# First chunk in its own order, last chunk's integers in two banks, new stage orders

### What is the reference?

```python
x = x + tanh(g_xattn) * xattn(layernorm(x), ctx, ctx, mask)
x = x + tanh(g_ffn) * ffn(layernorm(x))

# xattn: q, k, v = projections with bias; 16 heads of 8
scores = where(mask == 0, -1e9, einsum('bhqd,bhkd->bhqk', q, k) / sqrt(8))
out = einsum('bhqk,bhkd->bhqd', softmax(scores), v) @ w_o.T + b_o

# ffn: bitlinear(128 -> 512), exact gelu, bitlinear(512 -> 128)
def bitlinear(x, w, b):
    xn = rmsnorm(x)
    xq = round(xn * s).clip(-128, 127) / s     # s = 127 / max|xn| of the token
    wq = round(w * t).clip(-1, 1) / t          # t = 1 / mean|w|
    return xq @ wq.T + b
```

### What was edited?

Setup: Pool clears the tiles of one slot before the first chunk and those of the two others after chunk 1 is normalised; only rows 96 to 127 of `q_s` are cleared; VectorE clears two of the three `k_s`. The weights wq, wk, wv and wo have semaphores of their own and are transposed into other PSUM banks. Small loads and w1, w2 are issued on ScalarE's queue. The first chunk's stages stand ahead of the lists on all engines, k before q, and the ternary weights are made before the transposes of chunk 1's context. For the last chunk `hidden_T` and `down` alternate between two banks (`y_ps`, `o_ps`). All five lists are new.

```diff
+            def clear(i):
+                pool.wait_ge(ident_set, 3)
+                pool.wait_ge(q_zero, i + 1)
+                if i > 0:
+                    pool.wait_ge(xn_ready, 2 * PAIRS)
+                after(pool, v_zero, i, 1, 0)
+                nc.gpsimd.memset(q_s[i][MASK_ROW:P, :, :].bitcast(F32), 0.0).then_inc(q_zero, 1)
+                pool.wait_ge(q_zero, i + 2)
+                nc.gpsimd.memset(v_w[i][:, :], 0.0).then_inc(v_zero, 1)
...
+            root_norm(0)
+            normalise(0)
+            k_parts(0)
+            root_norm(1)
+            q_parts(0)
+            normalise(1)
+            clear(1)
+            clear(2)
+            pool.wait_ge(v_zero, V_SLOTS)
+            nc.gpsimd.memset(k_s[2][:, :, :, :].bitcast(F32), 0.0).then_inc(k_left, 1)
...
             def step(i):
-                order = ((hidden_integers, 3, 1), (root_norm, 8), (hidden_integers, 3, 2), (token_integers, 4),
-                         (q_parts, 7), (base_out, 4), (hidden_integers, 3, 3), (normalise, 8), (k_parts, 7),
-                         (centre, 5), (root_hidden, 4), (root_token, 5), (hidden_integers, 4, 0))
+                order = ((root_token, 2), (root_hidden, 1), (centre, 2), (hidden_integers, 1, 0),
+                         (hidden_integers, 1, 1), (token_integers, 2), (hidden_integers, 1, 2),
+                         (hidden_integers, 1, 3), (q_parts, 5), (k_parts, 5), (normalise, 6), (root_norm, 7),
+                         (base_out, 2))
...
+            sp.dma_start(mask_b[:, :], mask.rearrange("b x y s -> b (x y s)")).then_inc(mask_in, 16)
+            load_ctx(0)
+            sp.dma_start(w_raw[:, 1, :], wk).then_inc(w_in[0], 16)
             load_x(0)
...
+            sp.wait_ge(mask_set, 16)
+            keep_rows(0)
+            for n in range(3):
+                mask_to_memory(n)
+            load_x(1)
+            load_x(2)
+            constant_rows(0)
+            mask_rows(0)
+            load_ctx(1)
+            keep_rows(1)
+            spread_k(0)
+            spread_q(0)
+            out_bias_rows()
+            bias_rows()
...
             def hidden_T(c, j):
...
-                after(pe, y_ready, c, PAIRS, j)
+                after(pe, y_ready, c, PAIRS, j - 1 if c == CH - 1 and j > 0 else j)
+                to = qT_pss[lane(c, j)]
...
             def step(i):
-                order = ((scores_max, 0, 1, 0), (in_transposes, -2), (down, -3, 1), (scores_max, 0, 1, 1),
-                         (att_transposes, -1), (scores_max, 0, 2, 0), (hidden, -2, 0), (scores_max, 0, 2, 1),
-                         (hidden_T, -3, 2), (scores_max, 0, 3, 0), (scores_max, 0, 3, 1), (hidden, -2, 1),
-                         (project_out, -1), (down, -3, 2), (max_transposes, 0), (hidden, -2, 2), (hidden, -2, 3),
-                         (hidden_T, -3, 3), (x_transposes, 2), (project_q, 2), (ctx_transposes, 2), (scores, 0, 0),
-                         (scores, 0, 1), (down, -3, 3), (project_k, 2), (scores, 0, 2), (scores, 0, 3),
-                         (values, 0, 0), (scores, 0, 4), (hidden_T, -2, 0), (project_v, 2), (scores, 0, 5),
-                         (down, -2, 0), (values, 0, 1), (hidden_T, -2, 1), (scores, 0, 6), (scores, 0, 7),
-                         (values, 0, 2), (scores_max, 1, 0, 0), (scores_max, 1, 0, 1), (values, 0, 3))
+                order = ((scores, 1, 5), (values, 1, 1), (hidden_T, -1, 1), (scores, 1, 6), (in_transposes, 0),
+                         (scores, 1, 7), (down, -1, 1), (values, 1, 2), (values, 1, 3), (hidden, 0, 0),
+                         (scores_max, 2, 0, 0), (scores_max, 2, 0, 1), (att_transposes, 1), (scores_max, 2, 1, 0),
+                         (scores_max, 2, 1, 1), (hidden_T, -1, 2), (scores_max, 2, 2, 0), (hidden, 0, 1),
+                         (scores_max, 2, 2, 1), (hidden, 0, 2), (scores_max, 2, 3, 0), (scores_max, 2, 3, 1),
+                         (project_out, 1), (hidden, 0, 3), (down, -1, 2), (max_transposes, 2), (x_transposes, 4),
+                         (project_q, 4), (ctx_transposes, 4), (hidden_T, -1, 3), (scores, 2, 0), (project_k, 4),
+                         (scores, 2, 1), (down, -1, 3), (project_v, 4), (scores, 2, 2), (scores, 2, 3),
+                         (hidden_T, 0, 0), (values, 2, 0), (scores, 2, 4), (down, 0, 0))
...
             pace(step)
+            hidden_T(CH - 1, 0)
+            for j in range(1, PAIRS):
+                hidden_T(CH - 1, j)
+                down(CH - 1, j - 1)
+            down(CH - 1, PAIRS - 1)
```

More of the change, by code:

```diff
@@ L185, in flamingo_kernel @@
         qT_ps = y_ps[:, 0:256].bitcast(BF16)
-        qT_int = y_ps[:, 0:256].bitcast(I16)
+        qT_pss = [ps[:, 0:256].bitcast(BF16) for ps in (y_ps, o_ps)]
+        qT_ints = [ps[:, 0:256].bitcast(I16) for ps in (y_ps, o_ps)]
+        y_outs = [ps[:, 320:448] for ps in (y_ps, o_ps)]
         in_ps = b_ps[:, 0:320].bitcast(BF16)
-        y_out = y_ps[:, 320:448]
         sum_ps = y_ps[:, 448:450]
         bias_ps = y_ps[:, 320:448]
+        s_flat = [ps[:, :, :, :].rearrange("p n b k -> p (n b k)") for ps in s_ps]
+        raw_T = (s_flat[0][:, 0:P], o_ps[:, 0:P], s_flat[1][:, 0:P], s_flat[1][:, P:2 * P])
         attT_ps = t_ps[0][:, :, :].rearrange("p n q -> p (n q)")
@@ L194, in flamingo_kernel @@
         maxT_ps = s_ps[0][:, :, :, :].rearrange("p n b k -> p (n b k)")[0:MAX_COLS, 0:TOK // 2].bitcast(BF16)
+        w_in = [sem(f"w_in{i}") for i in range(3)]
+        bias_in = sem("bias_in")
+        mask_in = sem("mask_in")
         weights_in = sem("weights_in")
-        rows_set = sem("rows_set")
+        rows_set = [sem(f"rows_set{i}") for i in range(SPREADS)]
+        bias_set = sem("bias_set")
         mask_set = sem("mask_set")
@@ L209, in flamingo_kernel @@
         ident_set = sem("ident_set")
-        tiles_0 = sem("tiles_0")
+        q_zero = sem("q_zero")
+        v_zero = sem("v_zero")
+        v_ones = sem("v_ones")
+        k_zero = sem("k_zero")
+        k_left = sem("k_left")
+        b1_zero = sem("b1_zero")
+        ones_set = sem("ones_set")
+        scale_0 = sem("scale_0")
+        setup_m = sem("setup_m")
         setup_v = sem("setup_v")
@@ L279, in flamingo_kernel @@
         y_ready = sem("y_ready")
+        W_READY = 7
         LN2_STEPS = 2 * PAIRS + 4
         HS_STEPS = PAIRS + 3
-        SETUP_DMAS = 15
+        SETUP_DMAS = 7
         SCALE_STEPS = 5
-        ROWS_DMAS = 9
+        ROWS_DMAS = 3
         BO_DMAS = 3
@@ L291, in pace, with lane @@
                 step(i)
+        def lane(c, j):
+            return j % 2 if c == CH - 1 else 0
         def after(eng, semaphore, c, per, n):
@@ L315, in load_ctx, with constant_rows, mask_to_memory, out_bias_rows @@
                 sp.dma_start(ctx_t[c % 2][:, :, :], ctx_v[c]).then_inc(ctx_in[c % 2], 16)
+            def constant_rows(i):
+                sp.wait_ge(k_zero, min(i + 1, SPREADS - 1))
+                if i == SPREADS - 1:
+                    sp.wait_ge(k_left, 1)
+                sp.wait_ge(q_zero, i + 2)
+                done = rows_set[i]
+                sp.dma_start(q_s[i][MASK_ROW:MASK_ROW + 3, :, :],
+                             one_rows[:, :].unsqueeze(1).to_broadcast([3, HP, TOK])).then_inc(done, 16)
+                for b in range(2):
+                    row = MAX_ROW + 3 * b
+                    sp.dma_start(k_s[i][row:row + 3, b, :, :],
+                                 one_rows[:, :].unsqueeze(1).to_broadcast([3, HP, TOK])).then_inc(done, 16)
+            def mask_to_memory(n):
+                sp.wait_ge(setup_m, 4 - n)
+                sp.dma_start(mask_rows_d[n, :].rearrange("(b s) -> b s", s=S), mask_p[:, n, :]).then_inc(mask_set, 16)
+            def out_bias_rows():
+                sp.wait_ge(setup_v, 5)
+                for n in range(3):
+                    sp.dma_start(bo_rows[n:n + 1, :].rearrange("p (j d) -> p j d", j=PAIRS),
+                                 bias_p[0:1, n, HID:HID + P].unsqueeze(1).to_broadcast([1, PAIRS, P]))\
+                      .then_inc(bias_set, 16)
+            def bias_rows():
+                sp.wait_ge(b1_zero, 1)
+                sp.wait_ge(setup_v, 9)
+                for n, (_, part) in enumerate(BIAS_TERMS):
+                    sp.dma_start(b1_rows[n:P:BIAS_ROWS, :], bias_p[0:P // BIAS_ROWS, part, 0:HID])\
+                      .then_inc(bias_set, 16)
             def keep_rows(c):
-                if c == 0:
-                    constant_rows()
-                    sp.wait_ge(mask_set, 16 * 4)
                 after(sp, k_ready, c - 2, 1, 1)
@@ L325, in mask_rows @@
             def mask_rows(c):
+                if c == 0:
+                    sp.wait_ge(mask_set, 16 * 4)
+                elif c < SPREADS:
+                    constant_rows(c)
                 after(sp, t_done, c - SPREADS, BATCHES, BATCHES)
@@ L359, in store @@
                 sp.dma_start(out_v[c], y_t[c % 2][:, :, :]).then_inc(y_stored[c % 2], 16)
```

(158 more changed lines are left out.)

71 lines of the change are left out of this document (18 added, 53 removed).

### What did one profiled run look like?

How to read it: one execution, slowest core, us unless ns; L and a number is a source line. 1 busy time by engine, 2 the same in 40 slices (tenths; PEclk the granted TensorE clock), 3 DMA queues, 4 the chain that set the end, 5 groups by cost and what they waited for, 6 DMA issues and landing times.

```text
span 502.2 us, 17236 instructions
## 1 busy us (share of the span) xinstructions
PE 374.9 (75%) x6832; PEld 267.4 (53%) x6832; DVE 331.2 (66%) x1053; ACT 297.5 (59%) x543; POOL 325.2 (65%) x481
## 2 busy tenths in 40 slices
PE   0164487768879778989897979798688896969353
PEld 0032256645757465747474748474657474848222
DVE  7542635648587838785878787868286969493731
ACT  1012032538686748776868696867577778485551
POOL 9458325564959684978796979795848676524621
PEclk9998568988999889979999999997899999698755
DMA  4427949494658574673666764685556645400001
GB/s 91 103 68 110 122 78 127 70 119 70 105 80 132 79 126 66 115 109 96 111 117 92 124 99 125 88 133 79 86 78 94 96 73 90 64 6 26 21 0 42
DMA packets 60490, 44.06 MB, mean 88 GB/s; under 512 B 5899, under 2 KB 60155, under 8 KB 60411
## 3 DMA queue, kind: packets, MB, share of 16 engines
q1 hardware_dynamic: 60411, 42.97, 54.0%
HBM read 12.49 MB, written 4.26 MB: 33 GB/s over the span
## 4 chain that ended last, share of the span: by engine, by line
PE 54%; DVE 13%; ACT 11%; issue 9%; POOL 7%; DMA 3%; SPq 1%; ACTq 0%; POOLq 0%; DVEq 0%
PE o_ps L490 14%; PE t_ps L475 7%; PE s_ps L458 6%; DVE row_max L938 6%; PE a_ps L530 4%; ACT hid L690 3%; PE a_ps L541 3%; PE y_ps L501 3%; PE y_ps L508 2%; ACT probs L625 2%; ACT L625 2%; PE a_ps L517 2%; POOL q_s L720 2%; DMA q_s<-maxT 2%; PE t_ps L550 2%
## 5 line engine op out<-in xcount | busy, mean ns | idle before, releaser
L938 DVE TENSOR_REDUCE row_max<-s_ps 128x8 f32<-128x512 f32 x128 | 83.0, 686 | 44.0 <-PE s_ps L458 42.5
L625 ACT ACTIVATE probs<-t_ps 128x512 f32<-128x512 f32 x128 | 71.1, 599 | 25.4 <-PE t_ps L475 25.1
L490 PE MATMUL o_ps<-v_w,probs 128*64 128x48 f32 x2048 | 78.9, 232 | 7.0 <-issue 6.2
L490 PEld LDWEIGHTS o_ps<-v_w,probs 128*64 128x64 f32 x2048 | 71.7, 147 | 10.3 <-issue 7.0
L782 POOL TENSOR_SCALAR centred<-x,minus_mean 128x128 f32<-128x128 f32 x64 | 22.9, 372 | 78.8 <-DVE minus_mean L984 78.8
L475 PE MATMUL t_ps<-q_s,k_s 128*64 128x64 bf16 x2048 | 53.1, 205 | 15.8 <-ACT probs L625 9.5
L458 PE MATMUL s_ps<-k_s,q_s 122*64 122x128 bf16 x1024 | 53.1, 235 | 14.6 <-issue 8.9
L475 PEld LDWEIGHTS t_ps<-q_s,k_s 128*64 128x64 bf16 x2048 | 44.3, 120 | 35.0 <-ACT probs L625 23.7
L775 POOL TENSOR_SCALAR hq_f<-hid,hs 128x512 f32<-128x512 f32 x64 | 44.2, 693 | 22.0 <-PE y_ps L501 19.1
L676 ACT ACTIVATE hqT<-y_ps 128x512 bf16<-128x512 int16 x64 | 37.9, 592 | 24.7 <-PE y_ps L501 24.7
L458 PEld LDWEIGHTS s_ps<-k_s,q_s 122*64 122x64 bf16 x1024 | 35.9, 117 | 28.1 <-issue 12.8
(11 more groups left out here) (139 smaller groups left out, 860.7 us busy)
## 6 DMA issues: line engine op xcount, KB each, us to landing
q_s<-q_p SPq DMA_DIRECT2D x96, 128.0 KB, 4.6
k_s<-k_p SPq DMA_DIRECT2D x192, 64.0 KB
x_t<-in_x SPq DMA_DIRECT2D x16, 256.0 KB, 6.4
ctx_t<-in_ctx SPq DMA_DIRECT2D x16, 256.0 KB, 6.4
out<-y_t SPq DMA_DIRECT2D x16, 256.0 KB, 5.8
keep<-mask_rows_d SPq DMA_DIRECT2D x16, 128.0 KB, 4.7
k_s<-mask_rows_d SPq DMA_DIRECT2D x16, 48.0 KB
q_s<-maxT SPq DMA_DIRECT2D x16, 48.0 KB
```

The costliest lines, as they stand in the source:

```text
L490: last = nc.tensor.matmul(o_ps[b * S:(b + 1) * S, at:at + VN], probs[j % 2][:, b, hp, :], v_w[c % V_SLOTS][:, first:first + VN], start=Tru ...
L625: nc.scalar.activation(probs[(u // 2) % 2][:, u % 2, :, :], t_ps[u % 2][:, :, :], ACT.Exp)\
L938: nc.vector.tensor_reduce(row_max[:, j, :, heads].rearrange("p i n -> p n i"), s_ps[f][:, :, :, :], AX.X, ALU.max).then_inc(s_maxed, 1)
```

### What were the times without the change?

| what | us |
|---|---|
| median of 3 runs | 497.24 (495.87 to 501.12) |
| the profiled execution's own time | 503.94 |
| its span | 502.2 |
| TensorE matmuls busy | 374.9 (75%) |
| VectorE busy | 331.2 (66%) |
| Pool (GpSimd) busy | 325.2 (65%) |
| ScalarE busy | 297.5 (59%) |
| first k split on Pool | 39.15 to 42.9 |
| one issue of a k transfer of the first chunk | 0.61 to 0.66 |
| first matmul for the maxima | at 57.91 |

### Faster or slower?

Change in run time: -3.6%.

The changed kernel took 482.15 us (median of 4 runs, 476.84 to 484.94) against 498.25 us measured beside it: a ratio of 0.964 (0.953 to 0.974). In later runs its median was 472.07 us of 6 runs against 500.11, a ratio of 0.943 (0.935 to 0.951).

A forecast was written before the change was run, and what follows sets the result against it. Between start and end the prediction took a pace of 25.3 us a chunk, with PE busy for 22 of 25 us. Start 17, end 4 and orders 3 off 497 gave 473 us, 8 times in 10 between 457 and 485.

The forecast's parts named there:

- The start's term: Up to the first maxima: they begin at about 37 us instead of 57.9, 21 sooner; 17 us counted after some comes back.
- move into a wait for transfers: At the start: making the ternary weights was to fall into a wait for transfers, part of first maxima at about 37 us.
- The give-back that was forecast: Between chunks 0 and 1: Pool clears the two other slots, chunk 1's splits wait; 21 us sooner becomes 17.
- The end: Last chunk's integers: two banks overlap a pair's transposes with the pair before, about 1.4 us a pair instead of 2.4; 3 to 4 us gained.
- 0 to 0.3 us a chunk: Chunks between start and end: gain from the new stage orders, 3 us in all; at most some 3 us a chunk possible.
- The strongest way to the other side: New orders bring a wait round the engines: 1.8 us a chunk, 27 over 15 chunks, giving 500 us; slower by over 1%: 0.03.

### Why was the prediction right in sum and wrong in two of its terms?

**The main cause is the new start.** The row maxima of the first chunk begin at 45.0 us instead of 57.9, and the first copy of the maxima at 53.5 instead of 65.9; with the new start and the two banks alone, under the old stage lists, ten runs took 481.4 us in the mean, where 23 runs of the kernel before took 500.0. The other way round, the new lists on the old start took 503.6 us (median of four runs) against 497.8: no gain. Which part of the new start brings how much (the clears, the order of the loads, k before q) was not tried apart. The prediction of 473 us against 497 put 17 of its 24 us on the start; the changed kernel took 482.15 us in one set of runs and 472.07 in another, 16 and 28 us less than the kernel before beside it. Over all ten runs it is 23.0 us less in the mean, close to the forecast, and in part by luck: by the traces the start was 4 to 5 us short, the end brought 1.3 us more than forecast, and the chunks between them some 5 us, where 3 were forecast.

**The start's term was too large, 17 us forecast and 12 to 13 measured.** The forecast had the first chunk's q and k rows in place at about 37 us, and that was right but for 2 us: the first k transfer was issued at 18.6 us (15 us for the inputs, for which the forecast named no row, and 3.7 for the split make 18.7), the eighteen issues took 11.8 us (12 forecast), and the last landed at 35.1. With the ternary weights moved behind the first chunk's maxima, these began at 34.9 us. The step that failed is the one that let the ternary weights "move into a wait for transfers". They did not fit in it: on VectorE they run from 26.9 to 39.8 us, TensorE waits for them ahead of the second chunk's context, projections and only then the first chunk's maxima, and so the maxima begin 10 us later than their rows allow.

They also ran longer than they need, because Pool clears the other two slots at that time. The timeline of the changed kernel, and the two passes of one line by themselves (ns: shortest, median, longest):

```profile
32.26 3.67 POOL L890 MEMSET k_s<- 128x4096 f32 x1
32.52 4.02 DVE L952 TENSOR_SCALAR hid<-hid 128x512 f32<-128x512 f32 x2
...
36.57 0.76 DVE L956 TENSOR_SCALAR hid<-hid 128x512 bf16<-128x512 f32 x2
...
L952 DVE TENSOR_SCALAR hid<-hid x2: 406/2052/3698, 32.5 to 36.1; 128x512 f32<-128x512 f32 x2
```

The same line in the kernel that makes these weights later, with Pool at rest:

```profile
L952 DVE TENSOR_SCALAR hid<-hid x2: 420/424/427, 51.2 to 51.6; 128x512 f32<-128x512 f32 x2
```

The first of the two VectorE passes over 512 columns began beside Pool's clear, took 3.70 us and ended 0.3 us behind it; the second took 0.41 us, and with Pool at rest either takes 0.42. The Trainium skill's page "SBUF — State Buffer", section "Who interferes with whom", says that VectorE in a two-port mode and GpSimd share a pair of ports, which one instruction holds for its whole length while the other is blocked; the trace agrees, with a pass that ends 0.3 us behind the clear and the next at its full speed, though no row tells the mode of a pass. The two passes of the line before (L948) ended 0.3 us behind a clear as well. The four passes of the two lines took 6.2 us, and 1.7 with Pool at rest: 4.5 of the 10 us by their lengths. That the maxima would begin as much sooner with the clears at another time was not tried.

**The give-back that was forecast did not come, and another stood behind it.** Four us were taken off because the second chunk's splits wait for Pool's later clears. The second copy of the maxima followed the first after 22.65 us in one trace of the changed kernel and 24.95 in the other (23.5 before), so at most 1.4 us were lost there. What the clears did cost is the 4.5 us on VectorE. But the 10 us behind the ternary weights were not simply to be had either: with the weights made behind the first chunk's maxima, the first copy began only 6.0 us sooner, since VectorE stood at a later chunk's x ahead of the maxima; TensorE then waited for the weights at their new place, the first chunk's scores began at 59.8 us instead of 59.3, and the kernel was no faster (479.41 us, median of four runs).

**The end was right in kind and nearly in size, 4 us forecast and 5.3 measured.** Two banks let a pair's transposes run beside the pair before: from the start of the last integers to the end 9.9 us instead of 13.2, and 13.2 again when the last chunk was put back on one bank. The forecast had 1.4 us a pair, and so it was in the mean of the four. The other 2 us came from the lists: in the two kernels with the new lists and one bank 54.9 and 55.1 us remained behind the last copy of the maxima, against 57.1 before.

**The lists: "0 to 0.3 us a chunk" was a wrong picture, though not a wrong sum by much.** From the fourth copy of the maxima to the last, twelve chunks, four traces with the new lists took 285 to 290 us and two with the old lists 296.5 and 299: about 0.8 us a chunk. (Two further traces, one of either kind, took 304 and 307; each has two gaps of over 3 us in that stretch, of the sort told of below.) Over the three chunks ahead of them the same traces took 75 to 85 us with the new lists, and three traces with the old ones 73 to 75. There TensorE meets gaps, and its clock falls to half behind them. The changed kernel, in stretches of 5 us (stretch, length, busy us of PE, PEld, DVE, ACT, POOL, granted clock, DMA share, GB/s):

```profile
85.00:90.00 5.00, 4.71 (x133) 3.84 (x129) 2.81 (x14) 4.43 (x8) 4.52 (x5) 1.00 0.97 108
90.00:95.00 5.00, 2.75 (x36) 2.16 (x36) 1.69 (x4) 2.08 (x4) 4.82 (x8) 0.75 1.24 121
95.00:100.00 5.00, 4.63 (x41) 2.12 (x37) 2.96 (x5) 2.18 (x6) 0.91 (x1) 0.50 0.91 114
100.00:105.00 5.00, 4.68 (x19) 2.99 (x18) 4.67 (x19) 1.34 (x4) 0.22 (x1) 0.50 0.12 24
105.00:110.00 5.00, 4.22 (x25) 2.19 (x24) 2.72 (x9) 3.64 (x8) 3.16 (x6) 0.54 0.35 70
```

From 89.9 to 92.25 us PE waits for the third chunk's k transfers, whose last landing the trace has at 92.05 us. Then, from 92.5 to 109.6 us, it runs at 0.50, that is 1.2 GHz, busy for 84 to 94% of each stretch from 95 us on. The two chunks around this and the next gap took 27.9 and 30.2 us, against 23.2 to 24.6 in the last eight. So what the new lists win at the full clock they lose in part in the first chunks. How much is left is open: ten runs of the changed kernel and ten with the old lists differ by 4.4 us, give or take 6.2; the six of each that were made side by side, by 9.8, give or take 8.4. With the old lists on the new start the same wait comes (3.2 and 3.6 us in two traces), but the half clock lasts for 6.8 and 3.4 us only, where it was 17.1 above; why was not tried.

**The strongest way to the other side**, a wait that the new lists bring round the engines in every chunk, did not come about: at the full clock they are the quicker ones.

### What carries over to other kernels?

Work that is "hidden in a wait" must be shorter than the wait on every engine whose list it stands in: here a stretch of 13 us on VectorE stood ahead of TensorE's first maxima, and the memory clears beside it made it longer. Moving such work later moves the wait, so price it at the new place too. And compare stage orders by the pace at the full clock and by the clock itself: an order can be 0.8 us a chunk quicker and still gain little, if the first chunks run at half the clock.

### What did the runs show of the hardware?

TensorE stands still for 0.8 to 4.3 us at a time, in part in the middle of a group of matmuls, where it waits for nothing that the profile's views name. The changed kernel's timeline has one group of 16 cut in two:

```profile
113.77 0.32 PE L503 MATMUL t_ps<-q_s,k_s 128*64 128x64 bf16 x9
...
116.54 0.42 PE L503 MATMUL t_ps<-q_s,k_s 128*64 128x64 bf16 x7 [2.45 <-issue]
```

All sixteen wait for the same things, so the last seven had nothing new to wait for. In the stretches of 5 us around it (columns as above) the granted clock falls from 1.00 to 0.64 and 0.67, and the DMA share is 1.03 in the second (a packet counts in full where it begins, so a share can pass 1):

```profile
110.00:115.00 5.00, 4.09 (x127) 3.20 (x125) 2.81 (x11) 3.53 (x6) 4.12 (x9) 1.00 0.60 79
115.00:120.00 5.00, 3.46 (x62) 3.11 (x63) 1.16 (x3) 1.19 (x2) 0.00 (x0) 0.64 1.03 128
120.00:125.00 5.00, 5.00 (x110) 4.20 (x107) 3.13 (x13) 3.45 (x6) 4.21 (x5) 0.67 0.02 4
```

Between 60 and 440 us there were three gaps of over 0.85 us in the changed kernel (6.1 us in sum), six in the kernel before (15.9 us) and five in the longest execution with the new start, that of 497.7 us with the ternary weights made later (12.5 us). Four of the fourteen, of 1.9 to 4.3 us at the first maxima of a chunk, are waits of the program: they end 0.1 to 0.2 us behind the last landing of that chunk's k rows. Another of the last five stands in a group of 16:

```profile
152.43 0.38 PE L503 MATMUL t_ps<-q_s,k_s 128*64 128x64 bf16 x12
156.05 0.25 PE L503 MATMUL t_ps<-q_s,k_s 128*64 128x64 bf16 x4 [3.24 <-issue]
```

What the engine waits for inside a group was not tried by a run, but the traces point to its instructions. They have DMA packets of a kind of their own (the changed kernel's queue, kind: packets, MB, share):

```profile
q8 instruction: 54, 0.88, 0.9%
```

In the eight traces of this case, twenty gaps of 0.8 us or more stand at matmuls for which the program has no wait. Each of the twenty ended 1.3 to 1.9 us behind the end of one of these packets of 16 KB; in the gap above the packet ended at 114.73 us and the matmuls went on at 116.54. So instructions that arrive late are the likely cause; what makes them late stays open.

Of the five chunks in which a gap of over 3 us fell in the kernel before and in that longest execution, four took 28.7 to 33.7 us, where 23 to 25.5 are usual, and one, early in the kernel before, 25.2. So a gap mostly costs more than itself, by the halved clock behind it, and a few more or fewer of them are of the size of the 20 to 30 us between runs of one kernel; that they are the whole of it was not shown.
